# A four-layer graph network on one core: where rows, scores and step offsets are staged ahead of a segmented softmax

## The diff under test

1. The features are staged in 8 buffers of whole rows, 256 features and 4 scores for two relations. ScalarE writes the scores into the buffer, from tables that TensorE now makes ahead of tile 10 and not 14; the 15 separate stores of the scores are gone. The first 8 stores wait for the scores.
2. The selection matrix and the fields that it selects are also kept in f16, and the matmuls `step_field` and `row_places` read these; VectorE makes them ahead of `sel_ready`.
3. ScalarE collects 5 batches before the destination-score stage, then one after every second group (16), three as before, and 42 in the loop.
4. VectorE reads the offsets of the loop's steps two to a word, and parts them with register operations.
5. The scores and flags lie beside the ring; only the scan arrays lie on it. The wait for all stores stands just ahead of the first scan, and no longer ahead of the flags and of ScalarE's copies. Three of the four groups of scores are turned when 55 batches are collected.

```diff
-TABS_AT = 14
+TABS_AT = 10
+NFS = 8
-GC_FIRST, GC_ER, GC_ET = 4, 14, 3
+GC_WAIT, GC_ER, GC_ET = 5, 21, 3
+OPACK = 2 ** 15
-A_S = A_BIG
-A_FA = A_S + H * Q
+A_FA = A_BIG
 A_BA = A_FA + H * Q
-A_FL = A_BA + H * Q
+A_S = A_BA + H * Q
+A_FL = A_S + H * Q
+assert A_S >= A_RING + 2 * GB * FW
+G_EARLY = GR - 1
+B_EARLY = -(-G_EARLY * P // GB)
...
-                for t in range(NT):
-                    sp.dma_start(ftr[t, :, :, D:FW], ELS[:, t, 0:32].rearrange("p (r h) -> p r h", h=H)).then_inc(s["tab_st"], 16)
...
-                if i == TABS_AT - 2:
+                if i == 0:
                     store_scores()
                 sp.wait_ge(s["feat_ev"], i + 1)
-                c = i % 4
-                sp.dma_start(ftr[i // 4, :, 2 * c:2 * c + 2, 0:D], FS[:, c, :].rearrange("p (r d) -> p r d", d=D))\
-                  .then_inc(fs_st[c], 16)
+                sp.wait_ge(s["tab_st"], i + 1)
+                c, k = i % 4, i % NFS
+                sp.dma_start(ftr[i // 4, :, 2 * c:2 * c + 2, :], FS[:, k, :, :]).then_inc(row_dma[k], 16)
...
+            def row_scores(i):
+                c, k = i % 4, i % NFS
+                a.activation(FS[:, k, :, D:FW], ELS[:, i // 4, 8 * c:8 * c + 8].rearrange("p (r h) -> p r h", h=H), ACT.Copy).then_inc(s["tab_st"], 1)
             for i in range(NT * 4):
+                if i == NFS:
+                    act.wait_ge(s["tab_ev"], 2)
+                    for j in range(NFS):
+                        row_scores(j)
                 act.wait_ge(s["feat_mm"], i + 1)
-                if i >= 4:
-                    act.wait_ge(fs_st[i % 4], 16 * (i // 4))
-                a.activation(FS[:, i % 4, :], PS[i % 4][:, :], ACT.Copy).then_inc(s["feat_ev"], 1)
+                if i >= NFS:
+                    act.wait_ge(row_dma[i % NFS], 16 * (i // NFS))
+                a.activation(FS[:, i % NFS, :, 0:D], PS[i % 4][:, :].rearrange("p (r d) -> p r d", d=D), ACT.Copy).then_inc(s["feat_ev"], 1)
+                if i >= NFS:
+                    row_scores(i)
...
+            for b in range(GC_WAIT):
+                collect(b)
...
-                if g >= GC_FIRST and g % 2 == 0:
-                    collect((g - GC_FIRST) // 2)
+                if g % 2 == 0:
+                    collect(GC_WAIT + g // 2)
...
-            for b in range(got, NGB):
+            for b in range(got, B_EARLY):
                 collect(b)
-            act.wait_ge(s["r_all"], 1)
             for g in range(GR):
+                if g == G_EARLY:
+                    for b in range(max(got, B_EARLY), NGB):
+                        collect(b)
                 act.wait_ge(s["lane_mm"], g + 1)
...
+            for g in range(GR):
+                v.tensor_scalar(SEL16[:, g, :], TMP[:, 1024:1024 + STEPS], pcol[:, g:g + 1], None, ALU.is_equal)
+            v.tensor_copy(FL16.rearrange("p f n -> p (f n)"), Fl[:, 0:3, :].rearrange("p f n -> p (f n)")).then_inc(s["sel_ready"], 1)
...
+            def pair_offsets(step, n):
+                low = KW * (WINS - 1)
+                pairs = offsets(DVE, step, n // 2, low * (OPACK + 1))
+                at = []
+                for pair in pairs:
+                    for half in (pair & (OPACK - 1), pair >> 15):
+                        at.append(nc.s_assert_within(half, 0, low, skip_runtime_bounds_check_because="a window's number times its width"))
+                return at
...
-                offs = offsets(DVE, i * AU, AU, KW * (WINS - 1))
+                offs = pair_offsets(i * (AU // 2), AU)
...
-            dve.wait_ge(s["collected"], NGB)
-            for k in range(NSLOT):
-                dve.wait_ge(r_st[k], 16 * ((NGB + NSLOT - 1 - k) // NSLOT))
-            v.memset(cnt[:, 0:1], 0.0).then_inc(s["r_all"], 1)
...
-            dve.wait_ge(s["lane_ev"], GR)
-            Sf = S.rearrange("p h n -> p (h n)")
-            link(v.scalar_tensor_tensor(Sf, Sf, 0.2, Sf, ALU.mult, ALU.max))
+            for lo, hi in ((0, G_EARLY), (G_EARLY, GR)):
+                dve.wait_ge(s["lane_ev"], hi)
+                part = S[:, :, P * lo:P * hi]
+                link(v.scalar_tensor_tensor(part, part, 0.2, part, ALU.mult, ALU.max))
+            for k in range(NSLOT):
+                dve.wait_ge(r_st[k], 16 * ((NGB + NSLOT - 1 - k) // NSLOT))
             seg_scan(FA, ALU.max, True, 0, 1)
...
-                        ins = mm(PS[bank][:, 0:hi - lo], lhs(g), SEL[:, g, lo:hi], start=(g == 0), stop=(g == GR - 1))
+                        ins = mm(PS[bank][:, 0:hi - lo], lhs(g), SEL16[:, g, lo:hi], start=(g == 0), stop=(g == GR - 1))
...
-            pe.wait_ge(s["collected"], NGB)
+            pe.wait_ge(s["collected"], B_EARLY)
             pe.wait_ge(s["pool_link"], 3)
             for g in range(GR):
+                if g == G_EARLY:
+                    pe.wait_ge(s["collected"], NGB)
```

More of the change, by code:

```diff
@@ L78 @@
 RK, PACK = 4, 4096
+OPACK = 2 ** 15
+assert STEPS % 2 == 0 and AU % 2 == 0 and KW * WINS < OPACK
 RBLK = -(-TILES // RB)
@@ L140 @@
 SPAN = (2048 + 1 - (P - 1)) // P - 1
-assert A_ROW + 5 * Q <= A_END and A_ERS + P * SC * H <= A_END and A_KO + 3 * KOW // 2 <= A_ERW
+assert A_FS + NFS * 2 * FW <= A_END and A_ROW + 5 * Q <= A_END and A_ERS + P * SC * H <= A_END and A_KO + 3 * KOW // 2 <= A_ERW
 def build(nc, rec, x, xT, edge0, w0, a0l, a0r, cols, hrow, wrel, brow, wih, w1, w2, w3, b3, wp1, bp1, wl1, bl1, wr1, wp2, bp2, wl2, bl2, wr2,
@@ L230, in build @@
         IDI = EARLY[:, SB0 + 3 * Q:SB0 + 3 * Q + RSTEPS].bitcast(I32)
-        SELR = EARLY[:, SB0 + 4 * Q:SB0 + 4 * Q + GR * RSTEPS].rearrange("p (g s) -> p g s", g=GR)
+        SELR = EARLY[:, 53 * Q:53 * Q + GR * RSTEPS // 2].bitcast(F16).rearrange("p (g s) -> p g s", g=GR)
+        SEL16 = EARLY[:, 50 * Q:50 * Q + GR * STEPS // 2].bitcast(F16).rearrange("p (g s) -> p g s", g=GR)
+        FL16 = EARLY[:, SB0 + 4 * Q:SB0 + 4 * Q + 3 * Q // 2].bitcast(F16).rearrange("p (f n) -> p f n", f=3)
         SLO, KEY, DJ, IDX, WS, IOT = (ar(o, STEPS) for o in (A_SLO, A_KEY, A_DJ, A_IDX, A_WS, A_IOT))
-        OFF = ar(A_WI, STEPS).bitcast(I32)
+        OFF = ar(A_WI, STEPS // 2).bitcast(I32)
+        WSI = ar(A_WS, STEPS).bitcast(I32)
+        WSI2 = WSI.rearrange("p (n k) -> p n k", k=2)
         SEL = ar(A_SEL, GR, STEPS)
@@ L254, in build @@
         XT0 = ar(A_XT0, 2, NP)
-        FS = ar(A_FS, 4, 512)
+        FS = ar(A_FS, NFS, 2 * FW).rearrange("p k (r d) -> p k r d", d=FW)
         IE = ar(A_IE, Q).bitcast(I32)
@@ L312, in build @@
             pool_link lane_mm lane_ev flags_in flags_mm tail_ready tail_mm cin_ready cin_mm exp_ready exp_done
-            alpha_ready als_mm als_ev r_all r_oh r_wgt r_mm ld_hb ld_x ld_bc ld_wt1 ht_ready ht_add
+            alpha_ready als_mm als_ev r_oh r_wgt r_mm ld_hb ld_x ld_bc ld_wt1 ht_ready ht_add
             var_ready std_ready ln_done xt_mm xt_eva xt_evd h_mm h_ev m_mm m_ev chunk_ready chunk_used agg_eva
@@ L320, in build @@
         s = {n: sem(n) for n in names}
-        fs_st = [sem(f"feat_stored{i}") for i in range(4)]
         g_done = [sem(f"scores_gathered{i}") for i in range(NSLOT)]
-        f_done = [sem(f"rows_loaded{i}") for i in range(NRB)]
+        row_dma = [sem(f"row_buffer_moved{i}") for i in range(NRB)]
+        fs_all = [16 * len(range(k, 4 * NT, NFS)) for k in range(NFS)]
         g3 = [sem(f"rows_gathered{i}") for i in range(len(GROUPS))]
@@ L412, in _ @@
                 q = RB * (b % NRB)
-                sp.dma_start(FB[:, q:q + t1 - t0, :], rows_b[:, t0:t1, :]).then_inc(f_done[b % NRB], 16)
+                sp.dma_start(FB[:, q:q + t1 - t0, :], rows_b[:, t0:t1, :]).then_inc(row_dma[b % NRB], 16)
                 if b == NRB - 1:
@@ L497, in _ @@
             pool.wait_ge(s["idx_ev"], 1)
-            pool.wait_ge(s["tab_st"], 16 * NT)
-            for i in range(4):
-                pool.wait_ge(fs_st[i], NT * 16)
+            for k in range(NFS):
+                pool.wait_ge(row_dma[k], fs_all[k])
             pool.wait_ge(s["sel_free"], 1)
@@ L548, in zero @@
                 return a.activation(EARLY[:, lo:hi], ones[:, 0:1].to_broadcast([P, hi - lo]), ACT.Copy, scale=0.0)
+            for b in range(GC_WAIT):
+                collect(b)
+            for k in range(NFS):
+                act.wait_ge(row_dma[k], fs_all[k])
+            act.wait_ge(s["feat_mm"], NT * 4)
+            act.wait_ge(s["er_st"], 16)
+            act.wait_ge(s["erw_ready"], 1)
             for g in range(NG):
@@ L869, in _ @@
             for g in range(GR):
-                last = v.tensor_scalar(SEL[:, g, :], TMP[:, 1024:1024 + STEPS], pcol[:, g:g + 1], None, ALU.is_equal)
-            last.then_inc(s["sel_ready"], 1)
+                v.tensor_scalar(SEL[:, g, :], TMP[:, 1024:1024 + STEPS], pcol[:, g:g + 1], None, ALU.is_equal)
+            for g in range(GR):
+                v.tensor_scalar(SEL16[:, g, :], TMP[:, 1024:1024 + STEPS], pcol[:, g:g + 1], None, ALU.is_equal)
+            v.tensor_copy(FL16.rearrange("p f n -> p (f n)"), Fl[:, 0:3, :].rearrange("p f n -> p (f n)")).then_inc(s["sel_ready"], 1)
```

(18 more changed lines are left out.)

## What the kernel has to compute

```python
feat_all = jnp.einsum('ni,rhid->rnhd', inputs, conv_weights)     # 8 relations, 4 heads x 64
feat_src_e = feat_all[edge_type, edge_src]                       # one row of 256 per edge
feat_dst_e = feat_all[edge_type, edge_dst]
el = jnp.sum(feat_src_e * attn_l[edge_type], axis=-1)
er = jnp.sum(feat_dst_e * attn_r[edge_type], axis=-1)
e = jax.nn.leaky_relu(el + er, negative_slope=LEAKY_SLOPE)
m = jax.ops.segment_max(e, edge_dst, num_segments=N_NODES)
ex = jnp.exp(e - m[edge_dst])
alpha = ex / jax.ops.segment_sum(ex, edge_dst, num_segments=N_NODES)[edge_dst]
h = jax.ops.segment_sum(alpha[..., None] * feat_src_e, edge_dst, num_segments=N_NODES)
...
x = _layernorm(x + layer0); x = _layernorm(x + layer1); x = _layernorm(x + layer2); x = _layernorm(x + layer3)
```

## The kernel as it stood

| what | us |
|---|---|
| time, median of 3 runs (lowest, highest) | 1955.75 (1953.3, 1980.43) |
| profiled execution: its time, its span | 1965.95, 1964.2 |
| busy of the span: TensorE, VectorE, ScalarE, GpSimd | 1450.4, 1130.7, 771.8, 582.4 |
| features: first matmul, last store landed | 21.91, 182.6 |
| the 15 stores of the scores: first and last start | 57.0, 79.8 |
| row gather, 469 instructions: first and last start | 183.6, 878.3 |
| destination-score stage, TensorE from, ScalarE to | 185.6, 339.2 |
| count loop: first eviction, last addition | 361.3, 874.0 |
| first scan of the softmax | 900.0 |

### Its profile

One profiled execution on the slowest core, in us unless ns is written; L12 is line 12 of the kernel. 1 busy time (PEld: TensorE's weight loads), 2 busy tenths in 40 slices (PEclk: granted clock), 3 DMA queues, 4 the chain that ended last, 5 costly groups with the idle time before them and its releaser, 6 DMA issues.

```text
span 1964.2 us, 21737 instructions
## 1 busy us (share of the span) xinstructions
PE 1450.4 (74%) x5426; PEld 749.2 (38%) x5426; DVE 1130.7 (58%) x2924; ACT 771.8 (39%) x1160; POOL 582.4 (30%) x517
## 2 busy tenths in 40 slices
PE   5598997777555655642089999699998789889740
PEld 2354654211111111111077777454444444644530
DVE  5221222699888887858979988650532440530537
ACT  1024765576555655530010000137773247057012
POOL 0102777678778778870000000000000000000014
PEclk9799555755555555555579999899999889999875
DMA  5723666544555555551068887000000000000013
GB/s 212 68 104 132 203 201 207 176 146 155 187 188 164 183 186 165 181 171 45 0 218 288 275 269 238 1 1 24 1 1 1 33 1 1 1 1 0 12 52 72
DMA packets 98139, 223.93 MB, mean 114 GB/s; under 512 B 32984, under 2 KB 57476, under 8 KB 97540
## 3 DMA queue, kind: packets, MB, share of 16 engines
q1 hardware_dynamic: 74084, 158.00, 23.9%
q0 software_dynamic: 23968, 64.77, 12.1%
HBM read 140.09 MB, written 82.63 MB: 113 GB/s over the span
## 4 chain that ended last, share of the span: by engine, by line
PE 55%; POOL 18%; DVE 14%; issue 7%; DMA 2%; ACT 2%; SPq 1%; DVEq 1%; POOLq 0%; ACTq 0%
POOL arena L508 18%; PE bank L1610 15%; PE bank L1549 12%; PE bank L1427 5%; PE bank L1460 4%; PE bank L1446 3%; PE bank L1630 2%; DVE arena L1029 2%; PE bank L1682 2%; PE bank L1594 2%; DVE adjacency L961 2%; PE bank L1679 1%; PE bank L1578 1%; SPq L369 1%; PE bank L1668 1%
## 5 line engine op out<-in xcount | busy, mean ns | idle before, releaser
L508 POOL DMA_INDIRECT arena<-feat_table,arena x469 | 545.2, 1163 | 268.2 <-issue 141.1
L1497 PE MATMUL bank<-arena 128*128 128x480 f16 x586 | 312.1, 559 | 196.0 <-DVE arena L955 113.8
L578 ACT ACTIVATE arena<-bank 128x480 uint16<-128x480 f32 x586 | 299.3, 590 | 61.4 <-PE bank L1497 59.4
L516 POOL DMA_INDIRECT arena<-al_table,edge_ends x15 | 14.6, 971 | 1029.4 <-DMA al_table<-arena 1025.2
L1610 PE MATMUL bank<-arena 128*128 128x472 f16 x1440 | 294.1, 368 | 12.0 <-DVE arena L1179 8.1
L961 DVE TENSOR_TENSOR adjacency<-adjacency,arena 128x480 uint16 x586 | 232.9, 397 | 39.0 <-ACT arena L578 32.6
L1497 PEld LDWEIGHTS bank<-arena 128*128 128x128 f16 x586 | 60.5, 103 | 447.9 <-DVE arena L955 293.7
L1549 PE MATMUL bank<-arena 128*128 x966 | 228.5, 392 | 0.8 <-issue 0.3
L1610 PEld LDWEIGHTS bank<-arena 128*128 128x128 bf16 x1440 | 142.4, 99 | 163.8 <-issue 17.4
L955 DVE TENSOR_SCALAR arena<-iota,arena 128x480 f16<-128x480 f16 x586 | 198.4, 339 | 0.0
L1549 PEld LDWEIGHTS bank<-arena 128*128 128x128 f32 x966 | 174.8, 190 | 54.8 <-issue 33.1
(11 more groups left out here) (285 smaller groups left out, 1533.6 us busy)
## 6 DMA issues: line engine op xcount, KB each, us to landing
edge_rows<-arena SPq DMA_DIRECT2D x67, 910.0 KB, 4.1
arena<-edge_rows SPq DMA_DIRECT2D x117, 520.0 KB, 4.5
feat_table<-arena SPq DMA_DIRECT2D x60, 256.0 KB, 2.3
arena<-feat_table,arena POOLq DMA_INDIRECT x469
arena<-in_w SPq DMA_DIRECT2D x1, 2048.0 KB, 10.1
arena<-in_xT SPq DMA_DIRECT2D x1, 1920.0 KB, 18.3
arena<-in_x SPq DMA_DIRECT2D x1, 1792.0 KB
xt_table<-arena SPq DMA_DIRECT2D x3, 528.0 KB, 3.3
```

Of the source, the lines that this page charges most:

```text
L508: g.indirect_dma_start(out=SLOT[k][:, j, :], out_offset=None, in_=feat_t, in_offset=bass.IndirectOffsetOnAxis(ap=IE[:, GB * b + j:GB * b + ...
L578: a.activation(EV[st % AS].rearrange("p r k -> p (r k)"), PS[4 + st % 4][:, 0:R2 * KW], ACT.Copy)\
L1497: mm(PS[4 + st % 4][:, 0:R2 * KW], OHS[st % AS], OHK[st % AS], start=True, stop=True).then_inc(s["a_mm"], 1)
```

## A guess before measuring

Two chains bound the kernel up to the first scan at 900.0 us: GpSimd's gather, and destination scores plus count loop. The scan at about 870, 30 us earlier, gave 1955.75 - 30 = 1926 us, range 1908 to 1945.

## Measured

Change in run time: -1.1%.

| | us |
|---|---|
| kernel before, 10 executions, median (lowest, highest) | 1973.15 (1946.32, 1988.18) |
| changed kernel, 10 executions, median (lowest, highest) | 1936.34 (1930.12, 1939.01) |
| ratio, 95% interval | 0.9885, 0.9851 to 0.992 |
| profiled execution after: its time, its span | 1935.9, 1934.2 |

By the ratio the change takes 1.15% off; the two medians lie 1.87% apart. On another chip, where the kernel before took 1936.52 us (1929.55 to 1952.05) and the changed one 1931.34 us (1930.46 to 1937.96), the ratio was 0.9982 (0.9957 to 1.0006): nothing that can be measured.

The account below looks back on a forecast made before the run.

Parts of the forecast that it names:

- Features stored 28 us earlier: Staging of the features: without TensorE's wait and with f16 selections, the gather starts 28 us earlier, at 155.
- Five batches collected ahead of the destination scores, the loop 20 us late: Ahead of the destination scores: ScalarE waits through five batches, 44 us; stage starts near 200, count loop near 381, 20 late.
- 30 us of VectorE's waiting in the loop go because the gather is ahead: Count loop: of 32.6 us that VectorE lost behind ScalarE waiting for gathers, 30 go with the gather ahead.
- 8 us from the shorter reading of offsets: Turn starts of the count loop: of 38.7 us reading offsets, 8 are saved, since unpacking costs instructions too.
- 12 us less between the loop's end and the scan, with flags no longer behind the last store: Loop's end to first scan: 11 us of flags follow the loop directly, loop ends at 856, scan at about 870.
- 1955.75 less 30: Whole kernel: base time 1955.75 us less the 30 us by which the first scan comes earlier, giving 1926.

## Afterwards

### Why the prediction was wrong in its reasons and its base

The main cause of the measured 1.15% is the reading of VectorE's offsets two to a word. Put into the kernel before alone, it gave 1935.51 us on a chip where that kernel took 1943.46 to 2008.65, about what the whole change gave (1936.34 and 1931.34 us in the two comparisons). With the offsets read singly again in the changed kernel, on the chip where the whole change gained only 0.2%, it took 1951.16 us, 15 more than the kernel before there. The rest of the change roughly cancels: whole rows in the staging are worth 19 us, and the early collects cost 32; the f16 selections were not undone alone. Two steps of the forecast failed: the reason it gave for VectorE's shorter wait in the loop, and the single number from which it took its 30 us.

- **Features stored 28 us earlier: nearly right.** It was 25.4. TensorE's wait for ScalarE's copies fell from 19.9 to 3.0 us, the selections (the matmuls that pick the fields of each step, now in f16) from 13.3 to 4.2. With the scores stored apart from the features again, beside collects in the old order, the gather started 18.4 us later and the first scan came 18.7 later: what is saved there reaches the end nearly whole (19.1 us of time, from runs on two chips), since gather and destination-score stage start together.

- **Five batches collected ahead of the destination scores, the loop 20 us late: the size was nearly right, the judgement wrong.** The loop started 25.4 us late in spite of the earlier features. The forecast took this as the price for a gather that is ahead of the loop. With the collects in the old order the loop starts 51 us earlier, waits 6.5 us for ScalarE, and the kernel takes 1898.92 us against 1931.34 on the same chip. The gather was then 178 us ahead of the loop, as much as in the kernel before; a longer head start (228 us) buys 5 us of the loop for 51 in front of it. Of the 40.4 us by which the first scan came earlier, 32.4 reached the end; the span behind the scan was 9 us longer in that trace, and why is open.

- **30 us of VectorE's waiting in the loop go because the gather is ahead: the amount was right (29), the reason was not.** This is the step that failed. VectorE waited for ScalarE, ScalarE for a gather, and some gathers were long: 11 in the trace before lasted 2.3 to 7.5 us instead of 1.2, together some 43 us too much, and after the change none did. All gathers of the two traces, before and after (duration ns min/median/max, first and last start):

```profile
L508 POOL DMA_INDIRECT arena<-feat_table,arena x469: 942/1152/7462, 183.6 to 878.3; - x157
...
L514 POOL DMA_INDIRECT arena<-feat_table,arena x469: 940/1152/1557, 158.3 to 838.2; - x157
```

  One of the long ones in the timeline of the kernel before, from 460.86 us (start, duration, engine, line):

```profile
460.86 6.00 POOL L508 DMA_INDIRECT arena<-feat_table,arena  x1 [0.30 <-issue]
...
465.69 0.34 DVE L955 TENSOR_SCALAR arena<-iota,arena 128x480 f16<-128x480 f16 x1
...
467.16 0.95 POOL L508 DMA_INDIRECT arena<-feat_table,arena  x1 [0.30 <-issue]
468.01 0.20 DVE L974 COPY arena<-arena 128x64 f32 x1 [1.98 <-issue]
```

  VectorE runs without a gap to 466.03, the end of its turn; the gather that began at 460.86 ends at 466.86, 0.83 us after VectorE has stopped, and the next ones take 0.95. So it is with all 11, and with all 14 in a second trace of that kernel: each ends some 0.82 us after VectorE's last instruction ahead of a pause. GpSimd was shut out until VectorE paused. The Trainium skill (SBUF — State Buffer, "Who interferes with whom") says that VectorE's tensor_scalar may take, in its faster modes, a port pair that GpSimd shares, and that the second to ask is blocked fully; the 0.82 us after the pause agrees with a block, and not with a slower gather. What lets one gather in some thirty be held through up to fifteen steps, and lets the others pass, isn't shown, nor which of VectorE's three instructions of a step holds it.

  What takes the long gathers away is the paired offsets, with no longer head start: put into the kernel before alone they left none, and VectorE waited 5.3 us for ScalarE (loop 474.4 us instead of 512.7). Taken out beside collects in the old order they brought 13 back (loop 530.8 us, first scan 883.7; with them in, on another chip, 473.1 and 825.8). Only 3 of these 13 ended at a pause of VectorE, one in a gap of 0.14 us, and 9 while VectorE ran on, so a pause is not the only way out. With the offsets paired no trace of six has a long gather; read singly, three traces have 11, 14 and 13. Whether the register operations between VectorE's instructions do it or the shorter pause at a turn's start wasn't separated. A fourth, with the early collects kept and the offsets one to a word, has none either; GpSimd waited 53.6 us for ScalarE in that run, and it was the chip on which the kernel before was fast, so which of the two kept them away stays open: a head start may help too, but it isn't needed.

- **8 us from the shorter reading of offsets: mis-sized by half.** The pauses at the turns' starts went from 38.7 to 22.4 us; with the offsets read singly again the loop grew by 14.3 us and the time by 19.8. The unpacking, for which the forecast kept back the rest of the saving, costs next to nothing.

- **12 us less between the loop's end and the scan, with flags no longer behind the last store: the size was right (14.2 us instead of 26.0, first scan at 868.8 against 870), the credit wrong.** With flags, copies and turning put back behind all stores, the first scan came at 864.1 instead of 866.2. The loop is the last to end now, 15 us after the gather, and the old order would have waited for nothing.

- **1955.75 less 30: the base was not one number.** This step failed too: the changed kernel's 1936.34 is 19 us below 1955.75, and 37 below the 1973.15 of ten executions. The two profiled executions do differ by 30.0 us in span, but that of before took 1965.95 us. The 30 were read from it and taken from a median of three. The long gathers differ from run to run (11 and 14 of them in two traces, first scan 900.0 and 934.5), and executions of that kernel took 1929.55 to 2008.65 us, at a granted clock of 0.747 to 0.762 wherever that is on record. So the gain was 1.15% in one comparison and 0.2%, inside its interval, in another, while the changed kernel stayed between 1929.36 and 1939.01 in both. How many long gathers the executions near 1935 had wasn't seen, as none was traced.

### What to carry to other kernels

Before a wait is put down to a producer that is late, look at the longest instruction of that producer and not at its mean: a median of 1.15 us with a maximum of 7.5 here meant a producer that was blocked, and what took the block away lay in another engine's instructions. Consumers of a paced stream should be placed where the data is already there; waits put ahead of an independent stage and into it moved the loop behind it by 51 us here. A gain read from one trace is only worth as much as the executions around it agree.

### What was not expected of the hardware

A row gather issued by GpSimd took 0.95 us with VectorE idle and 1.16 beside VectorE's loop, and up to 11.1 us when it was shut out by a run of some fifteen steps of back-to-back VectorE instructions. In the kernel before all 25 such gathers ended only at a pause; in another version 9 of 13 ended while VectorE ran on, in five of them beside a VectorE instruction of 0.52 us instead of 0.33. Reading 32 offsets into registers held VectorE for about 2.3 us at each turn's start, 16 with their unpacking for 1.3.
